# Attention denominators: row sums from the exponentials, spread by GpSimd and two products, in place of 64 products with ones

## The edit

Each exponential also writes the sum of its row (`accum_out`) to one column of `den`; VectorE inverts the 16 columns of a tile at once, GpSimd multiplies them out over the feature columns of their heads (`rdx`, 128 columns for each of the two batches), and TensorE multiplies `rdx` by a 0/1 matrix, one product of 128 by 64 for each batch, which puts the inverse denominators into bank 6 where the sums stood. VectorE copies them to SBUF in place of the inversion, and multiplies as before. The products with ones and their constant are gone.

```diff
-        head_ones = sb("head_ones", [P, 4, 32])
+        pair_of = sb("pair_of", [P, S])
+        own_pair = sb("own_pair", [P, 2, HD])
+        den = sb("den", [P, 2, 4, 4])
+        rd = sb("rd", [P, 4, 4])
+        rdx = sb("rdx", [P, BT, P])
...
+            g.tensor_tensor(pair_of[:], ident[:, 0:S], ident[:, S:P], ALU.add).then_inc(s["consts_pool"], 1)
...
+            def spread_rd(t):
+
+                pool.wait_ge(s["rd_ready"], t + 1)
+                if t >= 1:
+                    pool.wait_ge(s["od_done"], t)
+                for b in range(BT):
+                    last = g.tensor_tensor(
+                        rdx[:, b, :].rearrange("p (r q x) -> p r q x", r=4, q=2),
+                        rd[:, :, 2 * b:2 * b + 2].unsqueeze(3).broadcast_to([P, 4, 2, 2 * HD]),
+                        own_pair[:].rearrange("p j d -> p (j d)").unsqueeze(1).unsqueeze(1)
+                        .broadcast_to([P, 4, 2, 2 * HD]), ALU.mult)
+                last.then_inc(s["rdx_ready"], 1)
...
             def pool_tile(t, u, first, last):
+                if t >= 1:
+                    spread_rd(t - 1)
...
+                if t >= 2 and r == 0:
+                    act.wait_ge(s["rd_ready"], t - 1)
                 for k in range(4):
                     last = a.activation(pp[:, r, k * T:(k + 1) * T], banks[r][:, k * T:(k + 1) * T],
-                                        ACT.Exp, bias=nmax[:, r, k:k + 1], scale=1.0)
+                                        ACT.Exp, bias=nmax[:, r, k:k + 1], scale=1.0,
+                                        accum_out=den[:, t % 2, r, k:k + 1])
...
-            def values(t, u, which):
-
-
-                if which == 0:
-                    pe.wait_ge(s["pt_evac_dve"], 2 * t + 2)
-                    pe.wait_ge(s["pt_evac_act"], 2 * t + 2)
-                    pe.wait_ge(s["v_evac"], t + 1)
-                    if t >= 1:
-                        pe.wait_ge(s["attn_ready"], t)
+            def values(t):
+
+                pe.wait_ge(s["pt_evac_dve"], 2 * t + 2)
+                pe.wait_ge(s["pt_evac_act"], 2 * t + 2)
+                pe.wait_ge(s["v_evac"], t + 1)
+                if t >= 1:
+                    pe.wait_ge(s["attn_ready"], t)
                 for b in range(BT):
                     for j in range(4):
                         at = (2 * b + j // 2) * P + (j % 2) * S
                         for r in range(4):
-                            lhsT = vm[:, t % 3, b * 4 + r, 32 * j:32 * j + 32] if which == 0 else head_ones[:, j, :]
-                            c = which * P + b * S
-                            last = mm(banks[6][32 * r:32 * r + 32, c:c + S], lhsT, ppT[:, r, at:at + S],
-                                      start=(which == 0 and b == 0 and j == 0),
-                                      stop=(which == 1 and b == 1 and j == 3))
-                if which == 1:
-                    last.then_inc(s["od_done"], 1)
+                            mm(banks[6][32 * r:32 * r + 32, b * S:b * S + S],
+                               vm[:, t % 3, b * 4 + r, 32 * j:32 * j + 32], ppT[:, r, at:at + S],
+                               start=(b == 0 and j == 0), stop=False)
+
+            def denominators(t):
+
+                pe.wait_ge(s["rdx_ready"], t + 1)
+                for b in range(BT):
+                    last = mm(banks[6][:, P + b * S:P + (b + 1) * S], rdx[:, b, :], pair_of[:],
+                              start=False, stop=(b == BT - 1))
+                last.then_inc(s["od_done"], 1)
...
-                    values(t - 1, 1 - u, 0)
+                    values(t - 1)
                 if t + 3 < NT:
                     transposes_in(t + 3, 1 - u)
                 transpose_probs(t, 0)
                 if not first:
-                    values(t - 1, 1 - u, 1)
+                    denominators(t - 1)
...
-                v.reciprocal(rden[:], banks[6][:, P:2 * P]).then_inc(s["rden_ready"], 1)
+                v.tensor_copy(rden[:], banks[6][:, P:2 * P]).then_inc(s["rden_ready"], 1)
                 dve.wait_ge(s["rden_ready"], t + 1)
                 v.tensor_tensor(attnT[:, u, :], banks[6][:, 0:P], rden[:], ALU.mult).then_inc(s["attn_ready"], 1)
+
+            def invert_den(t):
+                dve.wait_ge(s["exp_done"], 4 * t + 4)
+                if t >= 1:
+                    dve.wait_ge(s["rdx_ready"], t)
+                v.reciprocal(rd[:], den[:, t % 2, :, :]).then_inc(s["rd_ready"], 1)
...
                 scores_max(t, 3, first)
+                if not first:
+                    invert_den(t - 1)
```

More of the change, by code:

```diff
@@ L157, in perceiver_block @@
             tiles_hot carried_ready inv_in inv_done tokens_ready pieces_ready y_zeroed
-            nmax_ready xo_ready rden_ready rstd_ready
+            nmax_ready xo_ready rden_ready rd_ready rdx_ready rstd_ready
             waited_alone xT_mm xT_evac w1_staged h_mm tanh_done h_ready y_mm y_ready
@@ L273, in _ @@
             g.memset(head_of[:], 1.0)
-            g.memset(head_ones[:], 0.0)
+            g.memset(own_pair[:], 1.0)
             g.memset(vm[:], 0.0)
@@ L296, in _ @@
             g.affine_select(out=head_of[:], in_=head_of[:], compare_op=ALU.is_ge, fill=0.0, base=0,
-                            pattern=[[-HD, HEADS]], channel_multiplier=1).then_inc(s["consts_pool"], 1)
+                            pattern=[[-HD, HEADS]], channel_multiplier=1)
+            g.affine_select(out=own_pair[:], in_=own_pair[:], compare_op=ALU.is_ge, fill=0.0, base=0,
+                            pattern=[[-S, 2], [0, HD]], channel_multiplier=1).then_inc(s["consts_pool"], 1)
             pool.wait_ge(s["consts_pool"], 3)
@@ L300, in _ @@
                             pattern=[[HD, HEADS]], channel_multiplier=-1)
+            g.affine_select(out=own_pair[:], in_=own_pair[:], compare_op=ALU.is_ge, fill=0.0, base=S - 1,
+                            pattern=[[S, 2], [0, HD]], channel_multiplier=-1)
             nf = not_first[:].rearrange("p (b t) -> p b t", t=S)
@@ L306, in _ @@
                 g.tensor_tensor(pair_rows[:, c * S:(c + 1) * S], ident[:, 0:S], ident[:, S:P], ALU.add)
-            for j in range(4):
-                last = g.memset(head_ones[:, j, j * HD:(j + 1) * HD], 1.0)
-            last.then_inc(s["consts_pool"], 1)
+            g.tensor_tensor(pair_of[:], ident[:, 0:S], ident[:, S:P], ALU.add).then_inc(s["consts_pool"], 1)
             def queries(t, u):
@@ L357, in _ @@
             each_tile(pool_tile)
+            spread_rd(NT - 1)
             wait_normalised(pool, 0, 2)
@@ L679, in _ @@
             project_out(NT - 2, 0)
-            values(NT - 1, 1, 0)
-            values(NT - 1, 1, 1)
+            values(NT - 1)
+            denominators(NT - 1)
             project_out(NT - 1, 1)
@@ L958, in _ @@
             each_tile(tile)
+            invert_den(NT - 1)
             attention_out(NT - 2, 0)
```

## The computation

```python
def xattn(query, key, value, mask, Wq, bq, Wk, bk, Wv, bv, Wo, bo):
    q = (query @ Wq + bq).reshape(b, -1, 16, 8).transpose(0, 2, 1, 3)
    k, v = ...                                   # the same of ctx
    scores = jnp.einsum('bhsd,bhtd->bhst', q, k) / jnp.sqrt(8.0)
    scores = jnp.where(keep, scores, neg)
    w = jax.nn.softmax(scores, axis=-1)          # the row sums are its denominators
    w = jnp.where(keep, w, 0)
    out = jnp.einsum('bhst,bhtd->bhsd', w, v)
    return out.transpose(0, 2, 1, 3).reshape(b, -1, 128) @ Wo + bo

x = x + xattn(layernorm(x), ctx, ctx, mask, ...)
x = x + linear_recurrence(layernorm(x))          # cumulative sums over the 64 rows
x = x + moe(layernorm(x))                        # 4 layers, each routes a token to one of 16 experts
```

## Baseline

| | |
|---|---|
| time, median of 3 runs | 588.54 us (585.8 to 589.5) |
| the profiled execution: its time, its span | 584.25 us, 582.5 us |
| busy share of the span: TensorE, its weight loads | 85%, 69% |
| VectorE, ScalarE, GpSimd | 57%, 48%, 34% |
| from 125 to 140 us (attention), busy of 15.00 us: TensorE, VectorE, ScalarE, GpSimd | 14.23, 11.90, 11.16, 3.50 us |
| granted TensorE clock from 35 to 170 us | 1.00 |
| 256 exponentials (L446) | 68.0 us busy, 426 ns each |

### Profiler output for the unedited kernel

The page is one execution under the profiler, slowest core; times in us unless marked ns, Lnnn a source line. Parts: engine busy times, 40 slices in busy tenths (PEclk is TensorE's granted clock), DMA queues, the critical chain, the costliest instruction groups (busy, mean ns, idle before and its releaser), DMA issues.

```text
span 582.5 us, 16903 instructions
## 1 busy us (share of the span) xinstructions
PE 496.4 (85%) x5788; PEld 402.3 (69%) x5788; DVE 330.7 (57%) x746; ACT 276.9 (48%) x684; POOL 197.0 (34%) x243
## 2 busy tenths in 40 slices
PE   2699999999787768999877999967899987789894
PEld 1467877777554438999434999733799953489892
DVE  3468777877658674455185445429445526644452
ACT  1277766777572315665003666410566510266550
POOL 8222332231030164235225405513532540641352
PEclk9989999999999879999878999978899999799999
DMA  5642223300000201001201100120110120110005
GB/s 141 183 121 76 75 85 93 93 5 4 3 1 2 72 24 33 20 24 39 86 1 32 34 11 37 41 73 5 37 35 10 38 84 17 28 33 16 24 37 158
DMA packets 37315, 28.12 MB, mean 48 GB/s; under 512 B 5105, under 2 KB 33137, under 8 KB 37233
## 3 DMA queue, kind: packets, MB, share of 16 engines
q1 hardware_dynamic: 33136, 18.62, 11.3%
q0 software_dynamic: 4096, 8.40, 4.5%
HBM read 20.71 MB, written 6.29 MB: 46 GB/s over the span
## 4 chain that ended last, share of the span: by engine, by line
PE 63%; DVE 14%; DMA 6%; issue 6%; ACT 5%; POOL 3%; SPq 1%; DVEq 0%; POOLq 0%; ACTq 0%
PE bank L793 20%; PE bank L806 18%; PE bank L635 6%; PE bank L616 5%; DMA cur<-token_rows 3%; PE bank L594 3%; DVE ohr L1083 2%; DVE ppT L910 2%; DMA ppT<-token_rows,token_i 2%; DMA token_rows<-ysort,token_i 2%; PE bank L588 1%; PE bank L782 1%; PE bank L575 1%; PE bank L564 1%; POOL token_rows L389 1%
## 5 line engine op out<-in xcount | busy, mean ns | idle before, releaser
L1132 DVE SCALAR_TENSOR_TENSOR pp<-pp,bank 128x512 f32<-128x512 f32 x124 | 85.3, 688 | 127.0 <-ACT pp L531 114.3
L806 PE MATMUL bank<-w,pp 128*128 x992 | 135.9, 280 | 12.2 <-DVE pp L1132 9.1
L793 PE MATMUL bank<-vm,ppT 128*128 x992 | 136.2, 282 | 0.0
L806 PEld LDWEIGHTS bank<-w,pp 128*128 128x128 f32 x992 | 121.6, 193 | 15.4 <-issue 14.6
L793 PEld LDWEIGHTS bank<-vm,ppT 128*128 128x128 f32 x992 | 124.1, 196 | 1.3 <-issue 0.2
L531 ACT ACTIVATE pp<-bank 128x512 f32<-128x512 f32 x124 | 74.1, 598 | 97.3 <-PE bank L793 90.8
L522 ACT COPY ppT<-w 128x512 f32 x124 | 75.8, 611 | 60.5 <-DVE piece_tile L1105 59.9
L389 POOL DMA_INDIRECT token_rows<-ysort,token_i x64 | 62.3, 974 | 104.2 <-DVE ysort L1142 86.5
L382 POOL DMA_INDIRECT ppT<-token_rows,token_i x64 | 61.8, 965 | 64.4 <-PE bank L782 40.0
L689 PE MATMUL bank<-trib,onesb 128*128 128x512 bf16 x308 | 80.4, 421 | 0.0
L446 ACT ACTIVATE pp<-bank,nmax 128x128 f32<-128x128 f32 x256 | 68.0, 426 | 0.0
(11 more groups left out here) (182 smaller groups left out, 529.6 us busy)
## 6 DMA issues: line engine op xcount, KB each, us to landing
w<-in_L_ffn_W_dram SPq DMA_DIRECT2D x32, 256.0 KB, 3.5
cur<-token_rows SPq DMA_DIRECT2D x16, 256.0 KB, 3.7
cx<-in_ctx_dram SPq DMA_DIRECT2D x16, 128.0 KB, 2.5
token_rows<-cur SPq DMA_DIRECT2D x1, 1024.0 KB, 5.0
ppT<-token_rows,token_i POOLq DMA_INDIRECT x64
token_rows<-ysort,token_i POOLq DMA_INDIRECT x64
out_dram<-xs SPq DMA_DIRECT2D x4, 256.0 KB, 2.5
xs<-in_x_dram SPq DMA_DIRECT2D x1, 768.0 KB, 5.7
```

The lines of the kernel that those rows point to most:

```text
L793: last = mm(banks[2 + j % 2][:, c * P:(c + 1) * P], w1_piece[:, j % 2, c * P:(c + 1) * P], xT[:, ds(tile_of[j] * P, P)], start=True, stop= ...
L806: last = mm(banks[6 + j % 2][:, 0:D], hh[:, j % 2, c * P:(c + 1) * P], w2[:, ds(e * FF + c * P, P)], start=(c == 0), stop=(c == FC - 1))
L1132: v.scalar_tensor_tensor(hh[:, j % 2, :], th[:, j % 2, :], 1.0, banks[2 + j % 2][:, :], ALU.add, ALU.mult).then_inc(s["h_ready"], 1)
```

## On the chip

The edit cost 2.4% of the run time.

| | before | changed |
|---|---|---|
| median of the first series | 586.64 us (583.6 to 589.88, 10 runs) | 606.68 us (595.47 to 616.66, 10 runs) |
| the profiled execution: time, span | 584.25, 582.5 us | 613.83, 612.1 us |
| mean granted TensorE clock of the profiled execution | 0.954 | 0.912 |

The ratio is 1.0242, with a 95% interval of 1.0167 to 1.0317: the changed kernel is slower. Its runs spread over 21 us, those of the kernel before over 6 us. The ratio is taken over the runs within 1.5% of the fastest of their kernel, which are only three of the ten of the changed kernel; the medians of all ten stand at 1.034.

What follows compares the result with a forecast made beforehand. ScalarE was to bound the attention loop: 7.15 us plus 2.6 us for sums makes 9.75 us a tile, 1.6 above 8.13. Over 16 tiles that is +26 us: 588.5 + 26 = 614 us, range 590 to 638.

Steps and rivals of the forecast that it cites:

- The mechanism named in the forecast: Attention loop: the next scores overwrite the banks the exponentials read, so they wait for all sixteen; ScalarE becomes the limit.
- the size of the readout: ScalarE, attention loop: handing out each exponential's sum was estimated at 0.163 us, 2.6 us a tile.
- the fixed part of a ScalarE instruction: ScalarE: about 0.163 us of every 0.266 us exponential, as going from 128 to 256 columns adds 0.103 us.
- The forecast's 0.266 us between starts: ScalarE, before the change: a tile's sixteen exponentials take 4.25 us, taken as 0.266 us apart.
- The loop through ScalarE: Attention tile without sums: 2.74 us from masks to first exponential, 4.25 of exponentials, about 0.15 of signalling: 7.15 us.
- the forecast's 0.15 us of signalling: Attention tile: about 0.15 us of signalling, counted in the loop through ScalarE.
- the forecast's 9.75: Attention tile: ScalarE's loop with 2.6 us of sums, 9.75 us, against TensorE's 7.5 and today's 8.13.
- GpSimd's spread: Attention loop, after the fourth maximum: a microsecond, eating much of TensorE's gain but adding little once ScalarE is the limit.
- the products saved: TensorE, attention loop: 64 products (1.08 us) become two (0.45 us); about 0.6 us less a tile, 10 us over 16.
- VectorE's part: VectorE, attention loop: trades a slow reciprocal for a copy and a small reciprocal, and has slack.
- The forecast's case for a faster kernel: Sums under 0.02 us each leave TensorE's gain standing, about 579 us; faster by over 1% had chance 0.15.

## Looking back

### Why the prediction was right, and where a step missed

The forecast was: slower, 614 us (590 to 638), because each of the 16 exponentials of a tile pays for handing out its sum, ScalarE becomes the pace of the attention loop, and TensorE's gain is lost behind it. Two series gave 606.68 and 616.16 us, against 586.64 and 585.52 us before: ratios 1.024 (1.017 to 1.032) and 1.043 (1.033 to 1.053), or 1.034 and 1.052 if the medians are divided. The direction and the mechanism held; that the number came close is luck, as one term was too large and a loss that the forecast did not have made up for it.

**The main cause.** In the changed kernel ScalarE reads out a sum behind every exponential: 256 readouts behind 256 exponentials, listed with 252 ns in the mean. With the readout alone added to the kernel before, and the 64 products kept, a tile went from 8.13 to 8.65 us and the kernel took 601.07 us (ratio 1.024, 1.015 to 1.032). With the readout alone taken from the changed kernel the time fell from 616.16 to 592.73 us. The readout costs in two ways, which the next two paragraphs size: ScalarE's loop becomes the longest, and in the changed kernel TensorE's waits go with a granted clock of 0.50 to 0.54 in a part of most tiles. The mechanism named in the forecast, the next scores waiting for the last exponential because they overwrite its input, is the one in the chain of waits.

**The missed term: the size of the readout.** The forecast took 0.163 us for it, its estimate of the fixed part of a ScalarE instruction, and so 2.6 us a tile. The starts of the exponentials went from 0.251 to 0.343 us apart, and the sixteen from 4.25 to 5.70 us, so a readout costs 0.09 us and a tile 1.45 us, little more than half of the forecast. (The forecast's 0.266 us between starts was 4.25 us divided by sixteen, which also counts the end of the last exponential.) The loop through ScalarE, the 7.15 us that the forecast added up without sums and 1.45 us, comes to 8.60 us; the trace has 8.65 us (with 0.14 us from the end of the last exponential to the masks, 81.37 to 81.51, for the forecast's 0.15 us of signalling), and not the forecast's 9.75. That is only half a microsecond over the old pace of 8.13 us, so with this price the forecast's own sum would have given about 596 us, and the loss is 7 us over 14 tile intervals where the forecast had 26 us over 16 tiles. In the changed kernel's trace an exponential (411 ns) and its readout (252 ns) are listed with 663 ns in the mean, and the pairs start 343 ns apart: neither the forecast's fixed part nor the listed time of the readout was its price here, and the distance between starts was.

**What was not foreseen: the clock.** The total came out near the forecast because a second loss took the place of the missing part. In the trace of the changed kernel 10 of the 14 tile intervals behind the second tile's masks take about 10.2 us and 4 take 8.65 us. The extra 1.55 us of each lies in the masks, the scores and the first transposes behind them, which in all ten run at a granted clock of 0.50 to 0.54. The sum closes: from the second tile's masks to the last one's, 14 x 0.48 us (8.65 against the 8.17 us mean of before) is 7 us, 10 x 1.55 is 15.5 us, and the measured difference of the two traces over this stretch is 22.4 us. The whole span is 29.6 us longer (612.1 against 582.5); the other 7 us lie ahead of this stretch (1.1), between the last masks and the first routing product of the experts (3.7) and behind that (2.4), and were not traced to a cause. Ahead of the fall TensorE had been busy for 2.33 of 3.68 us: it had lost the 64 products and now waited three times, for GpSimd's spread, for VectorE's copy and for the last exponential. With six extra products a tile in those three gaps it was busy for 3.56 of 3.75 us, the scores stayed at full clock, and the kernel took 597.55 us instead of 616.16, with its slowest run below the fastest of the other. This is the larger half of the loss, and it came only with both parts of the change, less work for TensorE and more waits: with the readout and the 64 products together the clock held (8.65 us a tile at 1.00), and without the readout it held too (8.28 us a tile at 1.00).

The waits that go with the half clock are short: 0.3 to 0.6 us each in the trace of the changed kernel from 60 to 140 us. The kernel with six extra products in them took 18.6 us less. What remains open is why some tiles escape: the stretch ahead of the full-clock scores at 72.86 us shows the same 2.33 us busy as that ahead of the half-clock ones at 101.92 us, and without the readout TensorE was busy for 2.25 of the 3.31 us ahead of the masks and kept the full clock. How many tiles escape differs between executions, 4 of 14 in one trace of the changed kernel and 3 of 14 in the other, and its runs range over 21 us with the mean granted clock: 0.953 in the fastest (595.47 us), 0.911 in the slowest (616.66 us).

**The gain on TensorE never arrived.** The forecast put 0.6 us a tile on the products saved and expected GpSimd's spread to eat much of it. It ate all of it: with the readout gone, and so with sums that cost nothing, the new route took 8.28 us a tile against 8.13, and the kernel 592.73 us against 585.52 (ratio 1.013, 1.007 to 1.019; in the traces only 1.4 us of the difference lie ahead of the expert layers). VectorE's part held: its reciprocal of 0.95 us (L916) gave way to one of 0.25 and a copy of 0.28 us, and it is busy for 5.9 of 8.28 us. TensorE's work fell from 7.75 to 7.23 us a tile, but the products that use the inverses start only 1.15 us after the inversion's start, and VectorE's copy of the probabilities must wait for them, until 1.92 us after that start. The inversion itself stands behind the fourth maximum in VectorE's order; whether an earlier place for it would bring the gain back was not run. The forecast's case for a faster kernel, about 579 us if the sums were nearly free, falls with this: even free sums would not have made this kernel faster.

### What to carry to other kernels

When small instructions are added to an engine, price them by the distance between starts in the trace (here 0.09 us each, where the list had 0.25); read the chain for one period, and see which engine's loop becomes the longest. When work is taken from TensorE and its waits grow, look at the granted clock by stretch: here the stretches at 0.50 to 0.54 cost 1.55 us in 10 of 14 tiles, and the work that was saved was 0.5 us a tile. And look at when the work that replaces products is ready, and at what waits for it: here, without the readout, the new products started 1.15 us and VectorE's copy 1.92 us after the inversion, and the tile took 8.28 us instead of 8.13 with 0.5 us less work on TensorE.

### What the runs showed of the hardware that was not expected

- In the changed kernel an exponential of 128x128 with a sum output was two instructions, and the pair cost 0.343 us back to back against 0.251 us without the sum in the kernel before, though the second was listed with 0.20 to 0.31 us.
- TensorE's granted clock fell to 0.52 and came back to 0.99 within a tile (101.92 to 112.13 us), and to 0.50 to 0.54 in 10 of 14 tiles, though from 60 to 140 us none of its waits was longer than 0.6 us. With six products of 128x512 in bf16 a tile whose results nobody reads the granted clock was 1.00 from 34 to 157 us; TensorE's busy time ahead of the masks rose by 1.23 us (3.56 against 2.33), and the kernel was 18.6 us faster.
